# Expert coefficients through a 0/1 selection product, half the low parts on GpSimd, and a new order of the last head

**Trace summary.** One profiled execution on the slowest core, in us unless ns is written; L12 is line 12 of the kernel. 1 busy time (PEld: TensorE's weight loads), 2 busy tenths in 40 slices (PEclk: granted clock), 3 DMA queues, 4 the chain that ended last, 5 costly groups with the idle time before them and its releaser, 6 DMA issues.

```text
span 476.4 us, 7658 instructions
## 1 busy us (share of the span) xinstructions
PE 432.7 (91%) x2608; PEld 366.0 (77%) x2608; DVE 374.5 (79%) x823; ACT 300.1 (63%) x654; POOL 312.0 (66%) x320
## 2 busy tenths in 40 slices
PE   2846799999999999899999999999799998879995
PEld 2634688888888898789888888888588877667883
DVE  3557888878888887788888878898978667698874
ACT  1362677777767586768677767767557685346542
POOL 3165677789888887598796888788958644430310
PEclk9977799999999999999999999999989999999999
DMA  8511122111211212022212121111112200000001
GB/s 281 160 44 46 45 46 66 45 45 45 45 45 45 55 46 57 22 62 47 51 45 64 30 63 45 46 45 44 45 44 47 89 17 1 0 1 11 14 22 45
DMA packets 16246, 24.03 MB, mean 50 GB/s; under 512 B 2512, under 2 KB 6992, under 8 KB 16208
## 3 DMA queue, kind: packets, MB, share of 16 engines
q1 hardware_dynamic: 15744, 22.10, 18.7%
q0 software_dynamic: 320, 1.05, 0.7%
q10 hardware_dynamic: 144, 0.39, 0.2%
HBM read 5.71 MB, written 1.05 MB: 14 GB/s over the span
## 4 chain that ended last, share of the span: by engine, by line
PE 75%; DVE 12%; POOL 5%; ACT 3%; issue 2%; DMA 2%; SPq 0%; DVEq 0%; POOLq 0%
PE ps L901 58%; PE ps L913 14%; DVE normed L713 2%; PE ps L980 2%; DMA rows<-in_x 1%; DVE neg_max L732 1%; POOL rstd L464 1%; DVE probs L827 1%; POOL probs L481 1%; DVE stats L694 1%; POOL turned L469 1%; POOL attnT L489 1%; DVE turned L727 1%; ACT hT L552 1%; PE ps L907 1%
## 5 line engine op out<-in xcount | busy, mean ns | idle before, releaser
L481 POOL TENSOR_SCALAR probs<-probs,inv_sum 128x128 f32<-128x128 f32 (+7 forms) x128 | 96.1, 752 | 65.8 <-DVE inv_sum L737 65.0
L569 ACT ACTIVATE probs<-ps,neg_max 128x128 f32<-128x128 f32 (+7 forms) x128 | 95.7, 748 | 56.1 <-DVE neg_max L732 55.9
L582 ACT CAST probsT_hi<-ps 128x512 fp32r<-128x512 f32 (+1 forms) x192 | 90.5, 481 | 42.9 <-PE ps L913 41.5
L732 DVE TENSOR_REDUCE neg_max<-ps 128x1 f32<-128x128 f32 (+7 forms) x128 | 95.8, 748 | 25.0 <-PE ps L980 24.9
L751 DVE TENSOR_TENSOR probsT_lo<-ps,probsT_hi 128x512 fp32r<-128x512 f32 (+1 forms) x192 | 102.7, 549 | 15.6 <-ACT probsT_hi L582 15.1
L913 PE MATMUL ps<-ident,probs 128*128 128x128 f32 x592 | 96.4, 277 | 8.3 <-DVE probsT_lo L751 5.2
L469 POOL TENSOR_TENSOR turned<-turned,swapped 128x512 f32<-128x512 f32 x64 | 82.7, 1293 | 21.3 <-DMA swapped<-sin_part 21.3
L913 PEld LDWEIGHTS ps<-ident,probs 128*128 128x128 f32 x592 | 71.0, 142 | 19.5 <-DVE probsT_lo L751 6.9
L901 PE MATMUL ps<-k_hi,q_hi 128*128 128x128 f32 (+2 forms) x192 | 75.4, 393 | 2.4 <-ACT probs L569 2.2
L901 PE MATMUL ps<-k_lo,q_hi 128*128 128x128 f32 (+2 forms) x192 | 66.7, 347 | 0.0
L901 PE MATMUL ps<-k_hi,q_lo 128*128 128x128 f32 (+2 forms) x192 | 66.4, 346 | 0.0
(11 more groups left out here) (133 smaller groups left out, 889.9 us busy)
## 6 DMA issues: line engine op xcount, KB each, us to landing
swapped<-sin_part SPq DMA_DIRECT2D x128, 128.0 KB, 2.3
out_dram<-rows SPq DMA_DIRECT2D x4, 256.0 KB, 2.3
probs<-in_w_qk SPq DMA_DIRECT2D x1, 896.0 KB, 11.0
tables<-in_w_gate_up SPq DMA_DIRECT2D x1, 640.0 KB, 4.0
rows<-in_x SPq DMA_DIRECT2D x2, 256.0 KB, 5.0
probs<-in_w_vT POOLq DMA_DIRECT2D x1, 512.0 KB, 6.6
probs<-in_w_o POOLq DMA_DIRECT2D x1, 512.0 KB, 7.4
tables<-in_cos_t SPq DMA_DIRECT2D x1, 512.0 KB, 8.3
```

The lines of the kernel that those rows point to most:

```text
L481: pool.tensor_scalar(probs[:, t % 4, 0:w], probs[:, t % 4, 0:w], inv_sum[:, t:t + 1], 1.0, ALU.mult, ALU.mult).then_inc(probs_ready, 1)
L569: act.activation(probs[:, t % 4, 0:w], score_pair(t)[:, at:at + w], ACT.Exp, bias=neg_max[:, t:t + 1], accum_out=row_sum[:, t:t + 1]).then ...
L582: act.copy(probsT[t // TPB][0][:, j0:j0 + k, P * (t % TPB):P * (t % TPB + 1)], bank_of(unit)[:, 0:k * P].rearrange("p (j i) -> p j i", i=P ...
L732: dve.tensor_reduce(neg_max[:, t:t + 1], score_pair(t)[:, at:at + (t + 1) * P], AX.X, ALU.max, negate=True).then_inc(max_ready, 1)
```

**Starting point.**

| what | value |
| --- | --- |
| median of three executions | 479.96 us |
| the profiled execution | 478.15 us |
| its span | 476.4 us |
| TensorE matmul busy | 432.7 us (91%) |
| VectorE busy | 374.5 us (79%) |
| ScalarE busy | 300.1 us (63%) |
| GpSimd busy | 312.0 us (66%) |
| 400 to 420 us: TensorE, VectorE busy | 16.57, 14.31 us of 20 |
| 420 to 430 us: TensorE, VectorE busy | 7.54, 9.73 us of 10 |
| 430 to 440 us: TensorE, VectorE busy | 9.30, 8.63 us of 10 |
| 440 to 450 us: TensorE, VectorE busy | 10.00, 8.76 us of 10 |
| 450 to 460 us: TensorE, VectorE busy | 10.00, 7.67 us of 10 |

**Computes.**

```python
# B=2 batches, T=1024 tokens, M=128 features, H=8 heads, D=128
mod = (silu(c) @ wmod).reshape(B, 6, 1, M); sa, ca, ga, sb, cb, gb = mod[:, 0..5]
ga, gb = sign(ga) * max(|ga|, 0.25), sign(gb) * max(|gb|, 0.25)
h = layernorm(x) * (1 + ca) + sa
q, k, v = h @ w_aq, h @ w_ak, h @ w_av          # per head
s = rope(q) @ rope(k).T / 128, causal
x = x + ga * (softmax(s) @ v @ w_ao)
h = layernorm(x) * (1 + cb) + sb
shared = (silu(h @ shared_gate) * (h @ shared_up)) @ shared_down       # 128 wide
p = softmax(h @ router)                          # E=8
coef = p where among the two largest of the token, else 0              # (token, expert)
for e in 8 experts:                              # 64 wide each
    y_e = (silu(h @ gate[e]) * (h @ up[e])) @ down[e]
x = x + gb * (sum_e coef[:, e] * y_e + shared)
```

**Modification.** The coefficients of a batch get two more routing steps, which split them into a high and a low part, 16 columns per token. Once for each block (new step c), TensorE transposes the four tiles of this into 16 rows of 512, and VectorE copies them to SBUF. The bank that a routed group is multiplied with is then one matmul of a 16 x 128 matrix of zeros and ones, different for each pair, with these 16 rows (step C). The matrices are made once, by GpSimd. The spreads (s) are gone. The low parts of groups 0 to 9 are made by GpSimd, those of 10 to 19 by VectorE. The step U is split: U is now the gate and up products, u the silu and gate times up. LAST and BETWEEN are in a new order, with gate and up of groups 0 and 1 earlier.

```diff
--- before.py
+++ after.py
@@ -21,7 +21,7 @@
 PAIRS = 5
 GROUPS = B * NBLK * PAIRS
 EPS = 1e-5
-ROUTE = 13
+ROUTE = 15
 BLOCK = 512
 TPB = BLOCK // P
 SHIFT, SCALE, GATE = 0, 1, 2
@@ -86,12 +86,14 @@
     B * H - 1: {0: "K 2", 2: "L 2 0; L 2 1", 4: "K 3", 5: "K 4"},
 }
 LAST = """
-T' 4 1; I' 6; N' 6; I' 7; E 0; T' 5 0; N' 7; J 0 0; J 0 1; A' 0 0; T' 5 1; T' 6 0; T' 6 1; A' 0 1; T' 7 0; A' 0 2; A' 0 3
-T' 7 1; O' 0; J 0 2; U 0; J 0 3; A' 1 0; A' 1 1; A' 1 2; A' 1 3; A' 1 4; A' 1 5; A' 1 6; A' 1 7; J 0 4; G 1 0
-s 1; s 2; s 3; s 4; O' 1; G 1 1; F 1 0; U 1; H 0; F 1 1; M 3 0; M 3 1; C 1; Z 3
+T' 4 1; I' 6; N' 6; I' 7; N' 7; T' 5 0; A' 0 0; T' 5 1; T' 6 0; E 0; T' 6 1; A' 0 1; J 0 0; U 0; T' 7 0; A' 0 2; A' 0 3
+T' 7 1; O' 0; U 1; J 0 1; A' 1 0; A' 1 1; J 0 2; J 0 3; J 0 4; A' 1 2; u 0; A' 1 3; A' 1 4; A' 1 5; A' 1 6; c 0; A' 1 7; O' 1; H 0
+G 1 0; u 1; F 1 0; C 1
 """
-BETWEEN = {3: "Y 3 0; Y 3 1", 4: "L 3 0; L 3 1", 5: "J 1 0; E 1; J 1 1; J 1 2", 9: "J 1 3; J 1 4"}
-RING_STEPS = "QVTLFECB"
+
+BETWEEN = {2: "G 1 1; M 3 0; F 1 1", 3: "M 3 1; Z 3", 4: "Y 3 0; Y 3 1", 5: "L 3 0; L 3 1",
+           6: "E 1; J 1 0", 7: "J 1 1; J 1 2", 8: "J 1 3; J 1 4"}
+RING_STEPS = "QVTLFECBc"
 SPLIT_STEPS = "VTL"
 
 
@@ -99,17 +101,17 @@
     out = []
     for i in range(GROUPS + 3):
         if i < GROUPS:
-            out.append(f"U {i}")
+            out += [f"U {i}", f"u {i}"]
             if i % PAIRS:
                 out.append(f"C {i}")
-                if i + PAIRS < GROUPS:
-                    out.append(f"s {i + PAIRS}")
         if 0 <= i - 1 < GROUPS:
             out.append(f"H {i - 1}")
         if 0 <= i - 2 < GROUPS:
             out.append(f"D {i - 2}")
             if (i - 2) % PAIRS == PAIRS - 1:
                 out.append(f"q {(i - 2) // PAIRS}")
+        if i < GROUPS and i % PAIRS == 0:
+            out.append(f"c {i // PAIRS}")
         if i >= 3 and (i - 3) % PAIRS == PAIRS - 1:
             out.append(f"B {(i - 3) // PAIRS}")
         if i in BETWEEN:
@@ -246,6 +248,7 @@
         chosen = sb("chosen", [P, 2, TILES, E])
         rest = sb("rest", [P, TILES, E])
         coef = sb("coef", [P, B, TILES, E])
+        coef_parts = sb("coef_parts", [P, B, TILES, 2 * E], F32R)
 
 
         st_vT = probs[:, 0, :].rearrange("p (h d) -> p h d", d=D)
@@ -273,9 +276,11 @@
         def act_hl(i):
             return [probsT[1][s][:, i % TILES, :] for s in (0, 1)]
 
-        def coef_buf(i):
-            part = (turned, sin_part)[i % 4 // 2]
-            return part[:, i % 2, :].rearrange("p (t d) -> p t d", d=P)
+
+        def coef_rows(j):
+            return k_hl[0][j % 2][0:2 * E, 0:BLOCK]
+
+        pick = k_hl[0][0][0:2 * E, BLOCK:T].rearrange("p (g d) -> p g d", d=P)
 
         def yT(j):
             return probs[:, 3, (j % 2) * BLOCK:(j % 2 + 1) * BLOCK]
@@ -332,13 +337,14 @@
         route_steps = sem("route_steps")
         route_exp = sem("route_exp")
         tie_ready = sem("tie_ready")
-        coef_spread = sem("coef_spread")
+        pick_ready = sem("pick_ready")
         gate_filled = sem("gate_filled")
         up_filled = sem("up_filled")
         silu_ready = sem("silu_ready")
         gated_ready = sem("gated_ready")
         act_hi_ready = sem("act_hi_ready")
-        act_lo_ready = sem("act_lo_ready")
+        first_lo_ready = sem("first_lo_ready")
+        last_lo_ready = sem("last_lo_ready")
         y_filled = sem("y_filled")
         yT_ready = sem("yT_ready")
         stored = sem("stored")
@@ -350,6 +356,13 @@
             order = SPLIT if s is ring_hi_ready else RI
             eng.wait_ge(s, order[unit] + 1 - back)
 
+        def wait_activation(eng, i):
+
+            if i < GROUPS // 2:
+                eng.wait_ge(first_lo_ready, i + 1)
+            else:
+                eng.wait_ge(last_lo_ready, i - GROUPS // 2 + 1)
+
         def bank_of(unit):
             return ps[:, RING0 + RI[unit] % RING, :]
 
@@ -365,9 +378,6 @@
         def group(i):
             j, place = divmod(i, PAIRS)
             return j // NBLK, j % NBLK, (place - 1) % PAIRS
-
-        def coef_index(i):
-            return EPAIRS * (i // PAIRS) + i % PAIRS - 1
 
         def rope_chunk(n, c):
 
@@ -488,15 +498,16 @@
                 pool.wait_ge(outT_taken, NBLK * n + k + 1)
                 pool.tensor_tensor(part, part, headT[:, k, :], ALU.add).then_inc(outT_added, 1)
 
-            def spread_coef(i):
-                b, k, g = group(i)
-                c = coef_index(i)
-                pool.wait_ge(route_steps, ROUTE * (b + 1))
-                if c >= EPAIRS:
-                    wait_ring(pool, ring_filled, ("C", i - PAIRS))
-                pool.tensor_scalar(coef_buf(c).rearrange("p t (e d) -> p t e d", e=2),
-                                   view(coef[:, b, TPB * k, 2 * g:2 * g + 2], [[E, TPB], [1, 2], [0, P // 2]]),
-                                   1.0, 1.0, ALU.mult, ALU.mult).then_inc(coef_spread, 1)
+            def pick_rows():
+
+                wait_tile(pool, exp_ready, B * H - 1, 0)
+                high, low = (view(ident[0:2 * E, :], [[2, EPAIRS], [1, 2], [0, P // 2]], at) for at in (0, E))
+                pool.tensor_tensor(pick.rearrange("p g (e d) -> p g e d", e=2), high, low, ALU.add).then_inc(pick_ready, 1)
+
+            def activation_lo(i):
+                hi, lo = act_hl(i)
+                pool.wait_ge(act_hi_ready, i + 1)
+                pool.tensor_tensor(lo, act_buf(i), hi.bitcast(F32), ALU.subtract).then_inc(first_lo_ready, 1)
 
             for step in order("POOL"):
                 name, *of = step
@@ -510,8 +521,10 @@
                     add_out(*of)
                 elif name == "Z":
                     rstd_step(*of)
-                elif name == "s":
-                    spread_coef(*of)
+                elif name == "H" and of[0] < GROUPS // 2:
+                    activation_lo(*of)
+                elif step == ("K", 4):
+                    pick_rows()
 
         @block.scalar
         def _(act):
@@ -639,7 +652,7 @@
                     modulate(*of)
                 elif name == "J" and of[1] == 0:
                     route_exponent(of[0])
-                elif name == "U":
+                elif name == "u":
                     silu(*of)
                 elif name == "H":
                     activation_hi(*of)
@@ -816,6 +829,15 @@
                     dve.tensor_tensor(coef[:, b], chosen[:, 0], chosen[:, 1], ALU.add).then_inc(route_steps, 1)
                     after(12)
                     dve.tensor_tensor(coef[:, b], coef[:, b], rprob[:], ALU.mult).then_inc(route_steps, 1)
+                    after(13)
+                    high, low = (coef_parts[:, b, :, e:e + E] for e in (0, E))
+                    dve.tensor_copy(high, coef[:, b]).then_inc(route_steps, 1)
+                    after(14)
+                    dve.tensor_tensor(low, coef[:, b], high.bitcast(F32), ALU.subtract).then_inc(route_steps, 1)
+
+            def take_coef(unit):
+                wait_ring(dve, ring_filled, unit)
+                dve.tensor_copy(coef_rows(unit[1]), bank_of(unit)[0:2 * E, :]).then_inc(ring_done, 1)
 
             def gate_times_up(i):
 
@@ -823,7 +845,7 @@
                 dve.wait_ge(up_filled, i + 1)
                 dve.wait_ge(silu_ready, i + 1)
                 if i >= 2:
-                    dve.wait_ge(act_lo_ready, i - 1)
+                    wait_activation(dve, i - 2)
                 dve.tensor_tensor(gated_buf(i) if routed else act_buf(i), silu_buf(i), ps[:, 2 + i % 2, :],
                                   ALU.mult).then_inc(gated_ready, 1)
 
@@ -836,7 +858,7 @@
             def activation_lo(i):
                 hi, lo = act_hl(i)
                 dve.wait_ge(act_hi_ready, i + 1)
-                dve.tensor_tensor(lo, act_buf(i), hi.bitcast(F32), ALU.subtract).then_inc(act_lo_ready, 1)
+                dve.tensor_tensor(lo, act_buf(i), hi.bitcast(F32), ALU.subtract).then_inc(last_lo_ready, 1)
 
             for step in order("DVE"):
                 name, *of = step
@@ -876,12 +898,14 @@
                     router_logits(*of)
                 elif name == "J":
                     route(*of)
-                elif name == "U":
+                elif name == "u":
                     gate_times_up(*of)
                 elif name == "C":
                     times_coef(*of)
-                elif name == "H":
+                elif name == "H" and of[0] >= GROUPS // 2:
                     activation_lo(*of)
+                elif name == "c":
+                    take_coef(step)
                 elif name == "B":
                     add_rows(*divmod(of[0], NBLK), step)
 
@@ -955,9 +979,16 @@
                         ins = pe.matmul(bank[:, E * t:E * (t + 1)], hT[:, P * t:P * (t + 1)], router_sb[:], start=(t == 0),
                                         stop=(t == TILES - 1), skip_group_check=True)
                 elif kind == "C":
-                    c = coef_index(of[0])
-                    pe.wait_ge(coef_spread, c + 1)
```

(13 more changed lines are left out.)

**Effect.** Change in run time: +2.2%.

The kernel after the change takes 490.08 us (median of six executions, 487.2 to 492.39), the kernel before 479.48 us (six, 477.79 to 481.64). The ratio is 1.0222, with a 95% interval of 1.0173 to 1.027: 10.6 us slower. The prediction was 475.4 us.

What follows compares the result with a forecast made beforehand. TensorE alone was taken to pace about 437 to 467 us; before about 430 us VectorE, GpSimd and TensorE wait for one another. TensorE work 1.6 plus waits 3 gives 4.6 us: 480.0 - 4.6 = 475.4 us, range 471.5 to 479.0.

Steps and rivals of the forecast that it cites:

- 3 us back from TensorE's waits: Up to about 430 us: an earlier second normalisation and early gate and up products recover 3 of 5.7 us of waits.
- The price of the selection product: Sixteen routed groups: four transposes (0.44 us) become one 512-column matmul (0.23 us), 3.4 us less on TensorE.
- The rival: Block starts lose 1 us each, first ten groups 0.5 us each: 9 us, about 484.4 us; slower by over 0.5%: 0.10.
- the 1.23 us that they were priced at: Low parts on GpSimd: priced from an add of their size; an estimated 2.2 us per group leaves GpSimd room.
- lose 3.5 us: VectorE, more in the first half: ten low parts (6.9 us) go, coefficient copies and routing steps (3.4 us) come.
- TensorE alone paces its groups: From about 437 to 467 us the chain of waits is TensorE alone, nine matmuls of a group in 2.10 us.
- the four transposes of a block: New coefficient transposes on TensorE in each of four blocks: 0.44 us per block, 1.8 us in all.
- the last add of the attention output: On GpSimd, four coefficient spreads (2.54 us) no longer stand ahead of it, so the second normalisation starts earlier.

**Why the prediction was wrong.**

**The new order was taken for a gain and is the main cause of the loss.** The prediction counted 3 us back from TensorE's waits, since gate and up products of the first groups would fill them. With the order of the last head and of the steps between the groups put back, and all else left changed, the kernel took 483.19 us instead of 490.08: the order costs 6.9 of the 10.6 us. The step that failed is that work moved earlier fills a wait: TensorE's waits from 395 us to the end came to 8.4 us before, to 11.0 us after the change and to 6.4 us with the order put back. The change did move the gate and up products of group 0 ahead of the last tile's transposes. It also moved the router's logits, 1.9 us of TensorE, from a place ahead of TensorE's wait for the second-last tile of the last head to one behind that wait, where the last tile needed TensorE, and it put the first routing steps behind the last tile on VectorE. With the logits and the first routing steps (up to the normalised probabilities) alone put back the kernel took 485.61 us, 4.5 us less; which part of the order makes up the other 2.4 us, no run separates. In the trace before the change the logits start at 397.4 us and the coefficients are done at 410.7 us; after, 403.2 us and 416.5 us. All that hangs on the routing and on the last value product moved with them: the variance of the second normalisation was ready at 420.4 us before and at 429.3 us after.

**The granted clock took part.** Behind the longer waits and the 8-column matmuls TensorE ran at 0.50 (1.2 GHz) from 405 to 408 us, and nine matmuls took 2.93 us that took 1.92 us at a clock of 1.00, in the kernel with only the logits and the first routing steps put back. The prediction had no term for this. The runs tie the low clock to waits ahead of it, but none varies the clock alone, so its share of the 6.9 us stays open.

**The price of the selection product was taken from another shape.** The prediction priced it at 0.23 us, the pace of 512-column matmuls, against 0.44 us for the four transposes that it replaces, and summed 3.4 us less. The 0.23 us is the pace of 128-row matmuls among their like. The product has 16 rows and stands between products of 128. A routed group took 2.54 us before, of which 0.44 were the transposes, and 2.73 us after: the product costs 2.73 - 2.10 = 0.63 us, and the term of the sum is 16 x (0.63 - 0.44) = 3.0 us more. In the records of a group after the change, the matmuls start 0.32 us (into the 16-row one), 0.43 us (out of it) and 0.34 us apart, where others start 0.23 us apart. With the same product over 128 rows, 112 of them zero, the group took 2.32 us, 0.41 us less. In the old order this alone brought the kernel from 483.19 to 478.74 us, 4.45 us by the medians and 3.6 us by the ratios to the kernel before, which was timed beside each. In the new order it brought 1.8 us (488.26 us), within the scatter, and the profiled execution had more of the low clock. So of the 11.3 us between 490.08 and 478.74 us the order is 6.9 to 9.5 us and the 16 rows are 1.8 to 4.45 us, by which of the two is undone first.

The Trainium skill's page "TensorEngine Tiling (Array Packing)", under "Tiling Modes", says that changing the tiling mode drains TensorE. The gaps on both sides of the 16-row product agree with that, though no run here shows in which mode it ran. The Trainium skill's page "TensorE: Matmul & The Clock Gate", in the table under "Why this matters for your kernels", says that one matmul over 32 rows takes as long as one over 128. This case's trace differs for a 16-row matmul between 128-row ones, 0.63 against 0.23 us, and the measurement decides.

**The rival named the right places with the wrong size.** The prediction's strongest way to the slower side was 1 us at each block start for the coefficients in series, and 0.5 us in each of ten groups for GpSimd's low parts. After the change TensorE waited 1.1 us for the coefficients, 0.5 us for their copy to SBUF and 2.3 us for GpSimd's low parts in all, not 9 us. The low parts took 1.26 to 1.29 us each on GpSimd, near the 1.23 us that they were priced at. With all of them back on VectorE the kernel took 495.99 us in the new order (slower by 5.9 us, in executions with a lower clock) and 481.12 us in the old one (faster by 2.1 us by the medians, with intervals that overlap), so they don't explain the loss.

**VectorE was not relieved.** The prediction had it lose 3.5 us. Counted from the same step near 396 us to the end, its busy time went from 61.24 to 62.94 us. The copies (0.68 us each) and the added routing steps (0.2 us each) cost what was forecast. The prediction left out that work on GpSimd, here its low parts and an add, holds up instructions of VectorE that have two operands in SBUF, or that scale rows in SBUF: the probabilities' product took 0.82 and 1.30 us in place of 0.22 twice, one comparison 1.14 us in place of 0.22, one product with the gate 0.92 in place of 0.48, and the eight of the second normalisation 4.07 us in place of 2.43, 4.7 us together; the first of these fell beside the attention output's add on GpSimd, which the new order moved there. The kernel before lost 0.8 us in the same way, in one comparison of 1.06 us beside that add, so the growth is 3.9 us. With the old order put back that comparison took 1.06 us again, one routing step took 1.17 us beside a low part, the second normalisation took 2.13 us and all other such steps 0.2 us; so this cost, too, came largely with the order. The Trainium skill tells of it in "GPSIMD Engine Reference", section "Specifications": GpSimd's SBUF interfaces are shared with VectorE, with contention for VectorE's instructions "in a 2-port perf mode or with two SBUF inputs". This case's trace agrees for those with two inputs in SBUF (0.22 us became 0.82 to 1.30 us); in which mode the scaling ones ran, no run here shows.

**What was right.** Once the second batch's coefficients are there, TensorE alone paces its groups (from 456 to 478 us after the change); the four transposes of a block take 0.44 us. And without the four spreads on GpSimd the last add of the attention output does come sooner, if the order lets it: with the old order it started 12.2 us after the add before the last tiles (401.55 to 413.73 us), before the change 13.9 us (399.34 to 413.26 us), and with the new order 18.4 us (400.36 to 418.71 us).

With both the order and the 16 rows undone, the kernel took 478.74 us, 0.9991 of before (0.9967 to 1.0014). So these two make up the loss, and the rest of the change (coefficients transposed once a block, ten low parts on GpSimd) is worth nothing that was measured. An estimate from its trace (the slowest of its ten executions, 481.84 us) says where the gain went: sixteen groups of 2.32 instead of 2.54 us are 3.5 us less, but the four block transposes take 1.8 us, nine matmuls at the low clock behind a wait of 2.7 us took 3.67 us instead of 2.10, 1.6 us more, and TensorE's waits came to 8.9 us instead of 8.4.

**What to carry to other kernels.**

When an order is changed, list for each moved step the wait that it used to hide in: a step taken out of an idle stretch and put behind the wait lengthens the path by its whole duration, and by what a lower clock adds after a longer gap. Price a matmul from rows of its own number of rows and its own neighbours; if the contraction is much smaller than the neighbours', try it padded with zeros to their height, which here cost nothing and took 0.4 us off each group. When two or more parts change at once, undo them one by one and then together: here a part that gave 1.8 us in the bad order, within the scatter, gave 3.6 to 4.45 us in the good one, and another that seemed worth 5.9 us in the bad order was worth nothing that could be told in the good one.

**What was not expected of the hardware.**

A matmul over 16 rows with 512 columns among 128-row matmuls costs 0.63 us of TensorE's time, nearly three times the 0.23 us of the same product over 128 rows. The weight load isn't longer (0.18 us against 0.19 us); the gaps before and behind the product are. TensorE's granted clock fell to half behind waits of little over 1 us in a stretch where TensorE was busy some 60% of the time; the sixteen 8-column matmuls of the router took 1.91 us with the clock up for most of their run, and 3.21 us in an execution where it was at 0.50 from 403 us on. And a VectorE instruction of 0.22 us that meets a 1.28 us subtraction on GpSimd can take 1.30 us.
